# Both expert stages of a two-layer kernel: weights as the stationary operand, inner values made transposed, a block-wise order

## The diff under test

The stages run over 71 blocks, unrolled. Each block's expert weights are copied by VectorE into a small fixed buffer (`wup`, and `wse` in the second stage) and are the stationary operand, 128 columns at a time; the block is the moving one. The inner values thus come out with the inner index on the partitions, as the next product needs them, and the turns and their copies are gone. The first four biases become per-partition scalars (`bcol`), made once by one transpose; they are added in the ScalarE activation or in the VectorE operation that also multiplies. The wide bias copies over all partitions are no longer loaded, save that of the last bias. Each engine goes block by block, two blocks ahead with the first product.

```diff
 HB = 4
-PASSES = MAXB // (2 * HB)
-L1 = PASSES * 2 * HB
+BLOCKS = 2 * NB * T // P + E - 1
+HALVES = -(-BLOCKS // HB)
...
-        b12 = sb("b12", [P, E, 2 * F])
-        wnew = b12[:, 0:2, :].rearrange("p a n -> p (a n)")[:, 0:5 * P].rearrange("p (i n) -> p i n", i=5)
+        brow = sb("brow", [2 * E * 4, P])
+        bcol = sb("bcol", [P, 2, E, 4])
+        wnew = sb("wnew", [P, 5, P])
+        wup = sb("wup", [P, 3, 2 * F])
+        wse = sb("wse", [P, 2, FC, 2 * F])
...
+        def bank_up(l, n):
+
+            return bank[n % (UB if l == 0 else 2)]
+
+        def bank_second(n):
+
+            return bank[2 + n % GB]
+
+        def bank_out(n):
+
+            return bank[BANK_Y + n % 2][:, 0:P]
...
-                def first(h):
-                    for k in range(HB):
-                        n = g * 2 * HB + h * HB + k
-                        if l == 1:
-                            if h:
-                                v.wait_ge(m("o"), n - L1 - HB + 1)
-
-                            v.wait_ge(m("up"), n + 1)
-                            V.tensor_tensor(bS[:, k, :], bank[k][:, :], b12[:, bass.ds(ex_of[h][k], 1), :].squeeze(1), ALU.add).then_inc(m("s"), 1)
-                            v.wait_ge(m("s"), n - L1 + 1)
-                            V.tensor_tensor(bZ[:, k, :], bS[:, k, 0:F], bS[:, k, F:2 * F], ALU.mult).then_inc(m("z"), 1)
-                        else:
-
-                            v.wait_ge(m("g"), n + 1)
-                            V.tensor_tensor(bZ[:, k, :], bG[:, k, :], bank[k][:, F:2 * F], ALU.mult).then_inc(m("z"), 1)
-
-                def second(h):
-                    v.wait_ge(S["load_bias"], 32)
-                    for k in range(HB + 1):
-                        n = g * 2 * HB + h * HB + k
-                        if k < HB:
-                            v.wait_ge(m("dn"), n - L1 + 1)
-                            V.tensor_tensor(bS[:, k, :], bank[k][:, :], bgl[:, bass.ds(ex_of[h][k], 1), :].squeeze(1), ALU.add).then_inc(m("s2"), 1)
-                        if k:
-                            v.wait_ge(m("g"), n)
-                            V.tensor_tensor(bO[:, k - 1, :], bG[:, k - 1, :], bS[:, k - 1, F:2 * F], ALU.mult).then_inc(m("o"), 1)
...
+                def hidden(n):
+                    up = bank_up(l, n)
+                    if l == 0:
+                        v.wait_ge(m("g"), n + 1)
+                        V.tensor_tensor(bZ[:, n % 4, :, :], bG[:, n % 4, :, :], up[:, F:2 * F].rearrange("p (c n) -> p c n", c=FC),
+                                        ALU.mult).then_inc(m("z"), 1)
+                        return
+                    v.wait_ge(m("v"), n + 1)
+                    for c in range(FC):
+                        ins = V.scalar_tensor_tensor(out=bZ[:, n % 4, c, :], in0=up[:, c * P:(c + 1) * P], scalar=bias(0, n, c),
+                                                     in1=bS[:, n % 4, c, :], op0=ALU.add, op1=ALU.mult)
+                    ins.then_inc(m("z"), 1)
+
+                def stage_up(n):
+                    if n >= 3:
+                        v.wait_ge(m("up"), l * BLOCKS + n - 2)
+                    V.tensor_copy(wup[:, n % 3, :], (w0uv if l == 0 else w12)[:, bass.ds(ex_of[n], 1), :].squeeze(1)).then_inc(m("wu"), 1)
+
+                def stage_second(n):
+                    if n >= 2:
+                        v.wait_ge(m("dn"), n - 1)
+                    V.tensor_copy(wse[:, n % 2, :, :], wgl[:, bass.ds(ex_of[n], 1), :, :].squeeze(1)).then_inc(m("ws"), 1)
+
+                def gated(n):
+                    v.wait_ge(m("g"), BLOCKS + n + 1)
+                    for c in range(FC):
+                        ins = V.scalar_tensor_tensor(out=bO[:, n % 4, c, :], in0=bank_second(n)[:, F + c * P:F + (c + 1) * P],
+                                                     scalar=bias(1, n, FC + c), in1=bG[:, n % 4, c, :], op0=ALU.add, op1=ALU.mult)
+                    ins.then_inc(m("o"), 1)
+
+                def biased(n):
+                    if n == 0:
+                        v.wait_ge(S["load_bias"], 16)
+                    v.wait_ge(m("out"), BLOCKS + n + 1)
+                    if n >= 4:
...
+                    v.wait_ge(S["load_b"], 48)
+                    stage_second(0)
+                    stage_second(1)
+                    v.wait_ge(m("bc"), 1)
+                hidden(0)
+                stage_up(3)
+                hidden(1)
+                for n in range(BLOCKS):
+                    if l == 1:
+                        gated(n)
+                        if n:
+                            biased(n - 1)
+                    if n + 2 < BLOCKS:
+                        hidden(n + 2)
+                        if l == 1:
+                            stage_second(n + 2)
+                    if n + 4 < BLOCKS:
+                        stage_up(n + 4)
+                    if n % 8 == 3 and n + 5 < BLOCKS:
+                        ex_of += experts_from(mybir.EngineType.DVE, n + 5, min(8, BLOCKS - n - 5))
+                if l == 1:
+                    biased(BLOCKS - 1)
...
-                def turned(h, k, s_in, s_out):
-                    a.wait_ge(m(s_in), num(h, k) + 1 - (L1 if s_in == "to" else 0))
-                    A.activation(bT[:, k, :], bank[5 + k % 2][:, 0:2 * P], ACT.Copy).then_inc(m(s_out), 1)
-
+                def gate(n):
                     if l == 0:
-                        a.wait_ge(m("up"), num(h, k) + 1)
-                        A.activation(bG[:, k, :], bank[k][:, 0:F], ACT.Silu).then_inc(m("g"), 1)
+                        a.wait_ge(m("up"), n + 1)
+                        A.activation(bG[:, n % 4, :, :], bank_up(0, n)[:, 0:F].rearrange("p (c n) -> p c n", c=FC), ACT.Silu).then_inc(m("g"), 1)
+                        return
+                    a.wait_ge(m("dn"), n + 1)
+                    for c in range(FC):
+                        ins = A.activation(bG[:, n % 4, c, :], bank_second(n)[:, c * P:(c + 1) * P], ACT.Silu, bias=bias(1, n, c))
+                    ins.then_inc(m("g"), 1)
+
+                def shifted(n):
+                    a.wait_ge(m("up"), BLOCKS + n + 1)
+                    for c in range(FC):
+                        ins = A.activation(bS[:, n % 4, c, :], bank_up(1, n)[:, F + c * P:F + (c + 1) * P], ACT.Identity, bias=bias(0, n, FC + c))
+                    ins.then_inc(m("v"), 1)
...
-                def up(h, k):
+                def up(n):
+
+                    q, k = n // HB, n % HB
                     if k == 0:
-                        t_.wait_ge(m("xT"), 2 * g + h + 1)
-                    w = (w0uv if l == 0 else w12)[:, bass.ds(ex_of[h][k], 1), :].squeeze(1)
-                    if h and l == 0:
-                        t_.wait_ge(m("z"), num(h, k) - HB + 1)
-                    if h and l == 1:
-                        t_.wait_ge(m("s2"), num(h, k) - L1 - HB + 1)
-                    M(bank[k][:, :], bxT[:, h % 2, tile(k)], w, start=True, stop=True).then_inc(m("up"), 1)
-
-                def turn(h, k, src, s_in, s_out, s_free):
-                    n = num(h, k) - (L1 if s_in == "o" else 0)
-                    t_.wait_ge(m(s_in), n + 1)
-                    if k >= 2:
-                        t_.wait_ge(m(s_free), n - 1)
+                        t_.wait_ge(m("xT"), l * HALVES + q + 1)
+                    free = UB if l == 0 else 2
+                    if n >= free:
+                        t_.wait_ge(m("z"), l * BLOCKS + n - free + 1)
+                    t_.wait_ge(m("wu"), l * BLOCKS + n + 1)
+                    for j in range(2 * FC):
+                        ins = M(bank_up(l, n)[:, tile(j)], wup[:, n % 3, tile(j)], bxT[:, q % 2, tile(k)], start=True, stop=True)
+                    ins.then_inc(m("up"), 1)
+
+                def second(n):
+
+                    t_.wait_ge(m("z"), BLOCKS + n + 1)
+                    if n >= GB:
+                        t_.wait_ge(m("o"), n - GB + 1)
+                    t_.wait_ge(m("ws"), n + 1)
+                    for j in range(2 * FC):
+                        for c in range(FC):
+                            ins = M(bank_second(n)[:, tile(j)], wse[:, n % 2, c, tile(j)], bZ[:, n % 4, c, :],
+                                    start=c == 0, stop=c == FC - 1)
+                    ins.then_inc(m("dn"), 1)
+
+                def out(n):
+
+                    if l == 0:
+                        t_.wait_ge(m("z"), n + 1)
+                        if n >= 2:
+                            t_.wait_ge(m("y"), n - 1)
+                    else:
+                        t_.wait_ge(m("o"), n + 1)
+                        if n >= 2:
+                            t_.wait_ge(m("yb"), n - 1)
+                    src, w = (bZ, w0d) if l == 0 else (bO, w1d)
                     for c in range(FC):
-                        ins = nc.tensor.transpose(bank[5 + k % 2][:, tile(c)], src[:, k, tile(c)], ident)
-                    ins.then_inc(m(s_out), 1)
```

(231 more changed lines are left out.)

94 lines of the change are left out of this document (21 added, 73 removed).

## The computation

```python
def reference(...):
    ...
    def _swiglu(x, wg, wu, wd):
        return jax.nn.silu(x @ wg) * (x @ wu) @ wd
    for e in range(NUM_EXPERTS):
        out = out + w[:, e:e + 1] * _swiglu(xf, Wg[e], Wu[e], Wd[e])
    ...
    x1 = jnp.einsum('bsh,ehf->bsef', x, W1) + b1
    x2 = jnp.einsum('bsh,ehf->bsef', x, W2) + b2
    z = x1 * x2
    g = jnp.einsum('bsef,efg->bseg', z, Wg) + bg
    o = g * jax.nn.sigmoid(g) * (jnp.einsum('bsef,efg->bseg', z, Wl) + bl)
    y = jnp.einsum('bsef,efh->bseh', o, W3) + b3
    return jnp.einsum('bse,bseh->bsh', combine, y)
```

## The kernel as it stood

| quantity | before |
| --- | --- |
| time, median of 3 runs | 1374.49 us (1372.39 to 1381.97) |
| span of the profiled execution | 1371.1 us |
| TensorE busy | 1123.0 us, 82% |
| VectorE busy | 800.4 us, 58% |
| ScalarE busy | 502.0 us, 37% |
| GpSimd busy | 583.9 us, 43% |
| chain that ended last, TensorE's share | 49% |
| first product, stage one: first and last start | 399.4 and 527.4 us |
| first product, stage two: first and last start | 1055.6 and 1323.7 us |
| last product, stage two: first and last start | 1080.4 and 1338.8 us |
| TensorE busy from 1120 to 1200 us | 78.29 us, 98% |

### Profiler output for the unedited kernel

How to read it: one execution, slowest core, us unless ns; L and a number is a source line. 1 busy time by engine, 2 the same in 40 slices (tenths; PEclk the granted TensorE clock), 3 DMA queues, 4 the chain that set the end, 5 groups by cost and what they waited for, 6 DMA issues and landing times.

```text
span 1371.1 us, 20897 instructions
## 1 busy us (share of the span) xinstructions
PE 1123.0 (82%) x6836; PEld 670.0 (49%) x6836; DVE 800.4 (58%) x2040; ACT 502.0 (37%) x1137; POOL 583.9 (43%) x708
## 2 busy tenths in 40 slices
PE   2778787876649994699999999999942899999990
PEld 1356554555325663345556556456531455555550
DVE  2488888987422223435647767756554455565565
ACT  1334444433315553032442443343410344434440
POOL 0257777777524554503234455452353123222321
PEclk9999999998679997579999999999955999999995
DMA  7676776563145222101101112001112511111106
GB/s 295 146 184 158 171 180 151 131 167 86 39 117 192 79 78 71 59 9 36 37 26 48 31 49 63 27 28 30 29 43 69 173 32 35 36 37 35 36 20 192
DMA packets 96047, 117.28 MB, mean 86 GB/s; under 512 B 11176, under 2 KB 81320, under 8 KB 92984
## 3 DMA queue, kind: packets, MB, share of 16 engines
q1 hardware_dynamic: 86984, 97.46, 26.7%
q0 software_dynamic: 8704, 17.97, 4.0%
q10 hardware_dynamic: 256, 0.53, 0.2%
HBM read 85.35 MB, written 32.17 MB: 86 GB/s over the span
## 4 chain that ended last, share of the span: by engine, by line
PE 49%; DVE 5%; issue 3%; POOL 1%; DMA 1%; SPq 1%; ACT 1%; POOLq 0%; DVEq 0%; ACTq 0%
PE bank L1976 9%; PE bank L2218 4%; PE bank L1962 4%; PE bank L2161 4%; PE bank L2115 3%; PE bank L1986 3%; PE bank L2168 3%; PE bank L2198 2%; PE bank L2127 2%; PE bank L1970 2%; PE bank L2200 2%; PE bank L2187 2%; PE bank L2232 1%; PE bank L2183 1%; PE bank L1746 1%
## 5 line engine op out<-in xcount | busy, mean ns | idle before, releaser
L1163 POOL DMA_INDIRECT slots<-pay,slot x128 | 129.4, 1011 | 82.5 <-issue 71.6
L1178 POOL DMA_INDIRECT y<-region,xin x80 | 76.8, 960 | 190.9 <-ACT region L1540 170.6
L1976 PE MATMUL bank<-wgl,rows 128*128 x288 | 138.5, 604 | 5.8 <-ACT rows L1523 5.8
L979 DVE TENSOR_REDUCE rows<-bank 128x4 f32<-128x512 f32 x128 | 79.4, 683 | 74.4 <-PE bank L2115 74.1
L1523 ACT ACTIVATE rows<-bank 128x256 f32<-128x256 f32 x216 | 80.8, 382 | 101.4 <-PE bank L1970 100.3
L1178 POOL DMA_INDIRECT y<-hh,region x64 | 61.2, 957 | 119.9 <-ACT hh L1540 105.3
L734 DVE TENSOR_TENSOR rows<-bank,w0uv 128x512 f32<-128x512 f32 x72 | 49.7, 691 | 95.5 <-PE bank L1976 86.8
L1659 ACT ACTIVATE w0uv<-bank 128x512 f32<-128x512 f32 x128 | 66.1, 603 | 88.7 <-PE bank L2168 88.7
L726 DVE TENSOR_TENSOR rows<-region,bank 128x256 f32<-128x256 f32 x72 | 30.3, 421 | 113.4 <-ACT region L1528 113.4
L1970 PEld LDWEIGHTS bank<-consts,rows 128*128 128x128 f32 x432 | 57.9, 142 | 73.8 <-issue 50.6
L1201 POOL TENSOR_TENSOR region<-region 128x512 f32<-128x512 f32 x64 | 81.4, 1285 | 13.9 <-DVE region L866 12.8
(11 more groups left out here) (320 smaller groups left out, 2412.1 us busy)
## 6 DMA issues: line engine op xcount, KB each, us to landing
region<-vrdram SPq DMA_DIRECT2D x16, 1024.0 KB, 9.4
region<-vrdram SPq DMA_DIRECT2D x32, 512.0 KB, 8.7
xin<-slots SPq DMA_DIRECT2D x80, 65.0 KB
region<-slots SPq DMA_DIRECT2D x64, 65.0 KB
wgl<-in_wgl SPq DMA_DIRECT2D x1, 4096.0 KB, 13.0
rows<-y SPq DMA_DIRECT2D x8, 512.0 KB, 4.3
wgl<-y SPq DMA_DIRECT2D x8, 512.0 KB, 7.5
xres<-x SPq DMA_DIRECT2D x12, 256.0 KB, 2.3
```

The lines of the kernel that those rows point to most:

```text
L979: V.tensor_reduce(maxg[:, t, g * QD:g * QD + HG], bank[g].rearrange("p (h k) -> p h k", h=HG), axis=AX, op=ALU.max).then_inc(S["c_mx"], 1)
L1163: p.indirect_dma_start(io["slots"], bass.IndirectOffsetOnAxis(ap=slot_of(l, b)[:, k, t:t + 1], axis=0), pay_of(l, b)[:, k, t, :], None).th ...
L1178: p.indirect_dma_start(io["y"], bass.IndirectOffsetOnAxis(ap=xins[par][:, h, k, P + 1:P + 2].bitcast(U32), axis=0), bYs[par][:, h, k, :], ...
L1976: ins = M(bank[k][:, :], bT[:, k, tile(c)], wgl[:, bass.ds(ex_of[h][k], 1), c, :].squeeze(1), start=c == 0, stop=c == FC - 1)
```

## On the chip

The edit saved 4.6% of the run time.

The changed kernel takes 1316.39 us (median, 1311.85 to 1318.37), the kernel before beside it 1378.06 us: a ratio of 0.9543, with a 95% interval from 0.9508 to 0.9579, or 62 us less. The profiled executions spanned 1371.1 us before and 1312.7 us after.

A forecast was written before the change was run, and what follows sets the result against it. The prediction took TensorE to set the pace in both expert stages, with VectorE's loop limiting the second. First stage 22, second stage 12, dropped block 4 and bias load 6 made 44 us less: 1331 us, range 1300 to 1368.

The forecast's parts named there:

- TensorE sets the pace, and columns cost the same when they are cut: Both expert stages: TensorE sets the pace; a 128-column record costs about 0.11 us, so cutting 512-column records keeps product time.
- the sum: Whole kernel: 22 + 12 + 4 + 6 = 44 us less, giving 1331 us.
- First stage, 22 us less: First expert stage: from 1.8 us a block to 1.5 to 1.55 us for 71 blocks, 22 us less.
- The loop through VectorE: Second stage: VectorE's copies, other operations and wait for ScalarE, estimated at 1 us, need 3.3 to 3.6 us a block.
- The second stage's pace, 12 us from it: Second stage: 3.6 us a block before, TensorE alone then 3.2 us; 12 us of gain stay after VectorE's loop.
- eats half of the gain: Second stage: VectorE's loop of 3.3 to 3.6 us a block takes half of the gain; 12 us stay.
- The wide bias load, some 6 us: Start of the second stage: no longer held up by the wide bias load, some 6 us less.
- The dropped block, 4 us: Expert stages: 71 blocks instead of 72, counted as 4 us less in the total.
- the forecast 44 us: Whole kernel: the predicted total gain, 44 us less, to 1331 us.
- The way to a slower kernel: Both stages: weight loads stop hiding, 0.13 us a record, second stage 3.9 us a block, about 1390 us; slower chance 0.07.

## Review

### Why the prediction was right, and where its terms were off

The main cause of the gain is that the turns left a TensorE that was full. With two and four idle turns a block put back on it, the first stage grew from 112.8 to 125.6 us and the whole second stage from 245.0 to 263.7 us: 31.6 us of a gain of 58 us in the traces (24 of 62 us by the ratios). The wide bias load was worth 7 to 9 us: with it put back alone, the second stage took 8.8 us more in the trace, and the kernel 6.6 us more by the ratios. One block less is 5 us (1.6 and 3.4 us a block).

The remaining 12 us or so lie in the pace. With the idle turns put back, a block still took 1.67 and 3.67 us in full stretches of the two stages, where it took 1.73 and 3.82 before: 0.06 and 0.14 us, about 14 us over 71 blocks. The trace of the kernel before shows what stood there: in the second stage TensorE lost about 1.0 us for every four blocks behind ScalarE's copies of the turned values. Whether the missing copies or the block-wise order removed this wait was not tried apart.

- **TensorE sets the pace, and columns cost the same when they are cut.** Right in the main. A 128-column record was to cost 0.11 us; with VectorE's 1,024-column copy of the weights moved ahead, into its wait for ScalarE, 361 records fill 40 us, 0.111 us each, at a granted clock of 1.00, the 2.4 GHz level. The Trainium skill, in "TensorE: Matmul & The Clock Gate", section "Wait — 56ns, not 53.3ns?", gives start-to-start times of 55.6 ns for 128 columns and 215.7 ns for 512 when warm, with a small fixed part for each matmul. The records here come at twice the first (0.111 us) and, before the change, about twice the second (0.43 us), so the trace agrees. Cutting was not quite free: four records of 128 columns take 0.447 us (16 second-product records in 1.95 us, the last lasting 0.275), one of 512 took 0.429 (4 in 1.88 us, the last 0.592). With two such pieces a block in the first stage and six in the second, that is an estimated 10 us against the change, which the sum put at nothing. In the second stage TensorE was also less full before than its 98% said, by the 1.0 us for every four blocks, and behind the change it is VectorE's loop that sets the pace.
- **First stage, 22 us less.** It gave 18.9 us, 112.8 / 71 = 1.59 us a block and not 1.5 to 1.55. The forecast's own figures, 128 us less 71 blocks of 1.5 to 1.55, give 18 to 21.5 us and not 22. From 440 us on, it went at about 1.44 us (607 records in 67 us, 13 for each block with its input). The rest was lost ahead of 440 us, where TensorE was busy for 34.51 of 40 us and waited 5.5 us for input rows at a clock of 0.91. Before, this wait was 3.1 us.
- **The loop through VectorE.** A round of VectorE's copies and other operations and its wait for ScalarE was to set a pace of its own. Right in kind: it was to need 3.3 to 3.6 us a block, with a wait of 1 us for ScalarE and 1.1 us of copies. The trace shows 3.36 us, 1.10 us, and 0.68 + 0.43 us.
- **The second stage's pace, 12 us from it.** This is the term that was mis-sized. The pace before was read as 258 us for 72 blocks, 3.6 us each, from the first output product to the last. But 8 first products stood ahead of the first output product, and four blocks took 15.26 us in full stretches, 3.82 us each. The pace fell from 3.82 to 3.38 us, about 30 us over 71 blocks, where 12 were forecast.
- **The loop "eats half of the gain".** It ate 11 us, measured both with the copies of the weights cut to two columns and with the 1,024-column copy put earlier, where a block takes 3.24 us. Without the loop the pace would have fallen by 0.58 us a block, about 41 us, so it ate a quarter. It does hold for every block: VectorE's copies stand 3.36 us apart also where TensorE turns the next inputs.
- **The wide bias load, some 6 us.** Right: 6.6 us by the ratios, 6.8 us at the start of the stage in the trace, and 2 more behind it at the lower clock.
- **The dropped block, 4 us.** It is 5 us; the one of the first stage was in that stage's term.
- **What the sum left out.** The waits of TensorE behind ScalarE's copies in the kernel before, and, against them, the price of the cut records. The whole second stage gave 38.2 us where the sum had 22 for it with both dropped blocks; with the first stage's 3 us less and 1 us outside both, the forecast 44 us become the 58 us between the two traces. That 1331 us came so near 1316 owes something to luck: two terms that the sum put at nothing were an estimated 17 us for the change (the waits, 1.0 us for every four of 71 blocks) and 10 us against it (the cut records).
- **The way to a slower kernel.** Weight loads were to stop hiding in long chains, at 0.13 us a record. With the copy put earlier they fill the stage (PEld busy 40.00 of 40.00 us), but records still come at 0.111 us, so they stay hidden.

### What to carry to other kernels

Where an engine is full, count what each unit of work costs it, and take away work, such as a turn that the choice of the stationary operand makes needless; cutting wide products into 128-column ones cost 4% of their time here, 0.447 us for 0.429. Then look for the loop that runs through a second engine and back: its period is its busy time and its waits together, and an independent copy belongs inside the wait. A busy share of 100% doesn't prove a full engine; divide a stretch by its records and compare with the best stretch. And read a stage's pace from the middle of it, from one group to the same group later: a span from the first output to the last leaves out the work that stood ahead of the first.

### What the runs showed of the hardware

GpSimd's scatters took 958 ns in the kernel before and 1.19 to 1.20 us in most of the changed kernel's second stage, where the 0.68 us copy (L740) starts 0.40 us after them. With that copy ahead of the scatter they took 958 and 968 ns there. The groups' view of the changed kernel, second stage (1060 to 1240 us), and of the kernel with the earlier copy (1090 to 1250 us):

```profile
L1194 POOL DMA_INDIRECT y<-region,xin x30 | 35.8, 1192 | 65.2 <-ACT region L1558 60.6 <-issue 4.6
```

```profile
L1194 POOL DMA_INDIRECT y<-hh,region x26 | 24.9, 958 | 59.6 <-ACT hh L1558 59.6
```

With all copies cut they took 960 ns. So a float32 copy of weights on VectorE, from SBUF to SBUF, delays a scatter that GpSimd issues at the same time. By how much depends on when the copy ends. In the second stage the scatter at 1160.33 us lasts to 1161.53, and the copy L740 ends at 1161.41. In the first stage most scatters took 1.03 us, and the copy there is the short one:

```profile
462.18 1.03 POOL L1194 DMA_INDIRECT y<-region,xin  x1 [0.82 <-ACT region L1558]
...
462.67 0.42 DVE L735 COPY wup<-w0uv 128x512 f32 x1
```

The copy ends at 463.09 us and the scatter at 463.21. Both scatters end 0.12 us after the copy, and so do 41 of the 71 scatters of the first stage, those with a copy that ends 0.90 or 0.91 us after their start. In the kernel with the earlier copy, the short one ends at 1152.80 us, 0.81 us after the scatter's start, and the scatter takes its 0.96 us. So the end of the copy holds back the end of the scatter, and a copy that is over early enough costs it nothing. The Trainium skill, in "SBUF — State Buffer", section "SBUF: two separate sides", has the two engines lock a shared pair of ports against each other, also while GpSimd writes descriptors; the trace agrees with a lock that is held to the end of the copy. It cost no time here, as GpSimd waited over 2 us a block.
